# Four-layer mixture-of-experts network: three groups enter the last layer first, inverse roots on VectorE, unread products on TensorE

### Which function is being tuned?

```python
x = x + _L0_xattn_ref(_layernorm(x), ctx, ctx, ...)      # gated decay attention, 64 (batch, head) pairs
x = x + _L0_ffn_ref(_layernorm(x), ...)                  # 32 experts, top 4, capacity, shared expert
x = x + _L1_xattn_ref(ctx, _layernorm(x), ...)           # below
x = x + _L1_ffn_ref(_layernorm(x), ...)                  # below

# _L1_xattn_ref: dcwhz is a long convolution of ctx, independent of x
xr = _ffn(x, g1, be1, W1a, b1a, W1b, b1b)                # "A": layernorm, silu(y @ W1 + b1) @ W2 + b2, + x
y  = xr * dcwhz
y  = _ffn(y, g2, be2, W2a, b2a, W2b, b2b)                # "B"
# _layernorm: (x - m) * rsqrt(v + EPS) * g + b

# _L1_ffn_ref: every token goes through all 8 experts (256 -> 1024 -> 256)
router_probs = softmax(x @ w_router)
gate_weights = softmax(x @ w_gating / 0.1)
h = silu(x @ w_gate) * (x @ w_up);  expert_out = h @ w_down
cw = router_probs * gate_weights
cw = cw / (sum(cw) + 1e-09)
out = sum over experts of expert_out * cw
```

### What does the change do?

Four things: (1) `spare` issues matmuls whose results nobody reads, in bf16, 128x128 by 384 columns, at ten places; (2) `spreads`/`root`/`scales` with GpSimd's power become one `scales` with a first guess from the exponent bits and three Newton steps on VectorE, and `add_residual` waits for another semaphore; (3) the last layer's logits come straight from the tokens as stationary operand, for 12 tiles first and for 4 tiles later, and the fourth group is transposed within the first expert steps; (4) ScalarE's split of the first expert's weights comes earlier. The first 16 expert steps are written out instead of being the loop's first pass.

```diff
-            def spreads(kind, g):
+            def scales(kind, g):
...
                 last = dve.tensor_scalar(vA[:, 0, r], mv[:, r, 1], EPS, None, ALU.add)
+                j = 1 + "ABL".index(kind)
+                v, y, u, o = vA[:, 0, r], scl[:, j, r], u8[:, 0, :], ofs[:, j, r]
+                m = mv[:, r, 0]
                 if kind == "A":
                     last = dve.tensor_scalar(vA[:, 1, r], mv[:, r, 1], 1.0 + EPS, EPS * EPS, ALU.mult, ALU.add)
-                last.then_inc(spread[kind], 1)
-                dve.wait_ge(spread[kind], g + 1)
-
-            def scales(kind, g):
-
-                r = slice(4 * g, 4 * g + 4)
-                dve.wait_ge(rooted[kind], g + 1)
...
+                    v, y, u, o = vA[:, 0:2, r], scl[:, 0:2, r], u8[:, :, :], ofs[:, 0:2, r]
+                    m = m.unsqueeze(1).to_broadcast([P, 2, 4])
+                link(last)
+                link(dve.tensor_scalar(y.bitcast(I32), v.bitcast(I32), -0.5, 1597463007.0, ALU.mult, ALU.add))
+                for _ in range(3):
+                    link(dve.tensor_tensor(u, y, y, ALU.mult))
+                    link(dve.scalar_tensor_tensor(u, u, -0.5, v, ALU.mult, ALU.mult))
+                    link(dve.scalar_tensor_tensor(y, u, 1.5, y, ALU.add, ALU.mult))
+                dve.scalar_tensor_tensor(o, m, -1.0, y, ALU.mult, ALU.mult).then_inc(scaled[kind], 1)
                 dve.wait_ge(scaled[kind], g + 1)
...
+            router_shift(5, 0, 12, 1)
+            router_weights(0, 12, 1)
...
                     expert_low(it, local)
+                    if first and local == 0:
+                        turned_low("L", 3, bank=6)
+                    if first and local == 1:
+                        router_shift(6, 12, 4, 2)
+                    if first and local == 2:
+                        router_weights(12, 4, 2)
...
             def add_residual(g):
 
-                pool.wait_ge(block_added, 4 * g + 4)
+                pool.wait_ge(scaled["B"], g + 1)
...
-            for n in range(6):
+            for n in range(14):
                 gather(n)
-            pool.wait_ge(half_set, 1)
-            root("A", 0)
-            for n in range(6, 10):
+            add_residual(0)
+            for n in range(14, 16):
                 gather(n)
-            root("A", 1)
...
+            for g in range(1, 4):
+                add_residual(g)
             split_low(U_L1, 1)
...
+            def spare(bank, count):
+
+                for _ in range(count):
+                    pe.matmul(ps[:, bank, 0:384], idb[:, :], maskT[:, :], start=True, stop=True)
...
             last.then_inc(gates_done, 1)
+            pe.wait_ge(id2_done, 1)
+            spare(6, 42)
             pe.wait_ge(rows_done, 1)
...
             last.then_inc(rowsT_done, 1)
+            spare(6, 10)
...
             last.then_inc(pos1_done, 1)
+            spare(3, 36)
             pe.wait_ge(pos1_silu, 1)
...
             last.then_inc(pos2_done, 1)
+            spare(3, 30)
             pe.wait_ge(filt_done, 1)
...
             last.then_inc(filtF_done, 1)
+            spare(4, 8)
             pe.wait_ge(filtF_copied, 1)
...
             pe.wait_ge(zlin_copied, B)
+            spare(5, 220)
...
             pe.matmul(ps[:, 5, :], tri[:, 1, :], rhs, start=True, stop=True).then_inc(counts_done, 1)
+            spare(7, 80)
             pe.wait_ge(xT_copied, 8)
...
-            def turn(kind, g):
+            def turn(kind, g, idle=0, bank=2):
...
+                pe.wait_ge(xT_low, 8 + 2 * i)
+                spare(bank, idle)
                 pe.wait_ge(normed[kind], 4 * g + 4)
                 for c in range(2):
-                    pe.wait_ge(xT_low, 8 + 2 * (i - 1) + c + 1 if i else 8)
...
-            turn("A", 0)
+            turn("A", 0, 130)
...
-            turn("A", 1)
+            turn("A", 1, 16)
             block("A", 1, ("B", 0))
-            block("B", 0, ("A", 2))
+            block("B", 0, ("A", 2, 16))
...
-            block("B", 3, None, ("L", 1))
-            turn("L", 2)
-            turn("L", 3)
-            pe.wait_ge(evac_done, 4 * M_L1)
-            pe.wait_ge(xT_low, 32)
-            logits(3, 1, wg1H, wg1L, 16)
+            block("B", 3, ("L", 2), ("L", 1))
+
+            def router_logits(bank, first, count):
+
+                for n in range(first, first + count):
+                    o = ps[:, bank, (n - first) * 32:(n - first) * 32 + 32]
+                    for k in range(2):
+                        pe.matmul(o, xTH[:, k, n * P:(n + 1) * P], wg1HL[:, :, k, :], start=k == 0, stop=False, skip_group_check=True)
+                        last = pe.matmul(o[:, 0:16], xTL[:, k, n * P:(n + 1) * P], wg1H[:, k, :], start=False, stop=k == 1,
+                                         skip_group_check=True)
+                last.then_inc(logits_done, 1)
+
+            pe.wait_ge(evac_done, 4 * (M_L1 - 1))
+            pe.wait_ge(xT_low, 8 + 2 * len(TURNS) - 2)
+            router_logits(5, 0, 12)
...
             expert_up(0, 0)
             expert_up(0, 1)
-            pe.wait_ge(cw_done, 1)
-            with pe.Fori(0, N_L1 // 2 - 1) as it:
+            pe.wait_ge(evac_done, 4 * M_L1)
+            turn("L", 3, bank=6)
+            expert_up(0, 2)
+            pe.wait_ge(logits_read, 1)
+            expert_down(0, 0)
+            expert_up(0, 3)
+            pe.wait_ge(xT_low, 8 + 2 * len(TURNS))
+            router_logits(6, 12, 4)
+            expert_down(0, 1)
+            expert_up(0, 4)
+            pe.wait_ge(logits_read, 2)
+            expert_down(0, 2)
...
+            with pe.Fori(1, N_L1 // 2 - 1) as it:
                 experts(it, False)
```

More of the change, by code:

```diff
@@ L118, in build @@
         wg1 = at("wg1", [P, 2, 16])
-        wg1H = at("wg1H", [P, 2, 16], F32R)
-        wg1L = at("wg1L", [P, 2, 16], F32R)
+        wg1HL = at("wg1HL", [P, 2, 2, 16], F32R)
+        wg1H, wg1L = wg1HL[:, 0, :, :], wg1HL[:, 1, :, :]
         vext = at("vext", [P, NT, NH, DH + 1])
@@ L174, in build @@
         cb = at("cb", [P, 8], F32, end["ofs"])
-        half = at("half", [P, 2, 4], F32, end["cb"])
-        assert end["fH"] <= end["eS"] and end["fL0"] <= end["xn"] and end["half"] <= end["sc2"] and end["oT"] <= end["tri"]
+        u8 = at("u8", [P, 2, 4], F32, end["cb"])
+        assert end["fH"] <= end["eS"] and end["fL0"] <= end["xn"] and end["u8"] <= end["sc2"] and end["oT"] <= end["tri"]
         eHL = at("eHL", [P, RING, 2, EW], F32R, start["wS"])
@@ L299, in build @@
         bias_moved = sem("bias_moved")
-        half_set = sem("half_set")
         columns_ready = sem("columns_ready")
-        spread = {k: sem("spread" + k) for k in "ABL"}
-        rooted = {k: sem("rooted" + k) for k in "ABL"}
+        logits_read = sem("logits_read")
         scaled = {k: sem("scaled" + k) for k in "ABL"}
@@ L834, in spreads, with turned_low @@
                 last = dve.tensor_scalar(vA[:, 0, r], mv[:, r, 1], EPS, None, ALU.add)
+                j = 1 + "ABL".index(kind)
+                v, y, u, o = vA[:, 0, r], scl[:, j, r], u8[:, 0, :], ofs[:, j, r]
+                m = mv[:, r, 0]
                 if kind == "A":
                     last = dve.tensor_scalar(vA[:, 1, r], mv[:, r, 1], 1.0 + EPS, EPS * EPS, ALU.mult, ALU.add)
-                last.then_inc(spread[kind], 1)
-                dve.wait_ge(spread[kind], g + 1)
-            def scales(kind, g):
-                r = slice(4 * g, 4 * g + 4)
-                dve.wait_ge(rooted[kind], g + 1)
[L844 to L849, removed]
+                    v, y, u, o = vA[:, 0:2, r], scl[:, 0:2, r], u8[:, :, :], ofs[:, 0:2, r]
[7 more added lines that the diff above has]
+                dve.scalar_tensor_tensor(o, m, -1.0, y, ALU.mult, ALU.mult).then_inc(scaled[kind], 1)
                 dve.wait_ge(scaled[kind], g + 1)
-            def turned_low(kind, g):
+            def turned_low(kind, g, bank=2):
                 for c in range(2):
                     dve.wait_ge(xT_copied, 8 + 2 * turn(kind, g) + c + 1)
-                    dve.tensor_tensor(xTL[:, c, g * 512:(g + 1) * 512], ps[:, 2 + c, :], f32(xTH[:, c, g * 512:(g + 1) * 512]),
+                    dve.tensor_tensor(xTL[:, c, g * 512:(g + 1) * 512], ps[:, bank + c, :], f32(xTH[:, c, g * 512:(g + 1) * 512]),
                                       ALU.subtract).then_inc(xT_low, 1)
@@ L911, in _ @@
             combine(3)
-            spreads("A", 0)
             scales("A", 0)
@@ L922, in _ @@
             ffn_low("A", 0, 2)
-            spreads("A", 1)
+            scales("A", 1)
             ffn_low("A", 0, 3)
-            scales("A", 1)
             block_out("A", 0)
@@ L929, in _ @@
             gated(0)
-            spreads("B", 0)
             ffn_low("A", 1, 0)
@@ L944, in _ @@
             combine(11)
-            spreads("A", 2)
             ffn_low("B", 0, 2)
@@ L949, in _ @@
             gated(1)
-            spreads("B", 1)
+            scales("B", 1)
             turned_low("A", 2)
-            scales("B", 1)
             ffn_low("A", 2, 0)
@@ L966, in _ @@
```

(90 more changed lines are left out.)

### What does the profiler show before the change?

The page is one execution under the profiler, slowest core; times in us unless marked ns, Lnnn a source line. Parts: engine busy times, 40 slices in busy tenths (PEclk is TensorE's granted clock), DMA queues, the critical chain, the costliest instruction groups (busy, mean ns, idle before and its releaser), DMA issues.

```text
span 1943.9 us, 28641 instructions
## 1 busy us (share of the span) xinstructions
PE 1671.0 (86%) x9554; PEld 1436.7 (74%) x9554; DVE 1235.9 (64%) x2405; ACT 484.1 (25%) x824; POOL 482.1 (25%) x372
## 2 busy tenths in 40 slices
PE   4798624876988377769999999999999999999998
PEld 4797413523878366648888888888888888888887
DVE  4354388784655567646676766667676666666675
ACT  2444011221333144442122122122221212221211
POOL 1223423782772583111010101001010101011010
PEclk9898756987999679889999999999999999999999
DMA  9100000321775421000000000000000000000001
GB/s 373 39 1 12 17 0 30 136 78 60 238 239 155 159 81 30 1 17 34 16 33 16 19 29 16 32 16 32 16 32 16 32 16 18 31 16 32 16 0 44
DMA packets 53806, 105.99 MB, mean 55 GB/s; under 512 B 6512, under 2 KB 37808, under 8 KB 53744
## 3 DMA queue, kind: packets, MB, share of 16 engines
q1 hardware_dynamic: 21488, 63.21, 9.4%
q10 hardware_dynamic: 26112, 25.17, 4.2%
q0 software_dynamic: 6144, 16.79, 2.7%
HBM read 69.50 MB, written 35.65 MB: 54 GB/s over the span
## 4 chain that ended last, share of the span: by engine, by line
PE 76%; DVE 10%; issue 5%; POOL 3%; DMA 3%; ACT 2%; SPq 1%; ACTq 0%; POOLq 0%; DVEq 0%
PE ps L1717 37%; PE ps L1733 19%; PE ps L1811 3%; PE ps L1771 2%; DMA xl<-slots_in 2%; POOL yg L1518 2%; PE ps L1610 2%; PE ps L1830 1%; PE ps L1791 1%; DVE st L473 1%; PE ps L1666 1%; PE ps L1611 1%; PE ps L1690 1%; POOL ya L1518 1%; PE ps L1907 1%
## 5 line engine op out<-in xcount | busy, mean ns | idle before, releaser
L1717 PE MATMUL ps<-xTH,wH 128*128 128x512 f32 x1024 | 401.7, 392 | 0.0
L1717 PE MATMUL ps<-xTH,wL 128*128 128x512 f32 x1024 | 401.5, 392 | 0.0
L1717 PE MATMUL ps<-xTL,wH 128*128 128x512 f32 x1024 | 398.4, 389 | 0.0
L1176 ACT ACTIVATE sg<-ps 128x512 f32<-128x512 f32 x264 | 158.1, 599 | 905.1 <-PE ps L1717 905.0
L1038 DVE TENSOR_TENSOR hF<-sg,ps 128x512 f32<-128x512 f32 x256 | 175.8, 687 | 306.1 <-ACT sg L1176 306.1
L1468 POOL TENSOR_TENSOR wL<-wS,wH 128x1536 fp32r<-128x1536 f32 x32 | 112.4, 3513 | 923.0 <-ACT wH L1171 923.0
L1733 PE MATMUL ps<-wL,hH 128*128 128x256 f32 x1024 | 289.8, 283 | 0.0
L1733 PE MATMUL ps<-wH,hL 128*128 128x256 f32 x1024 | 289.7, 283 | 0.0
L1733 PE MATMUL ps<-wH,hH 128*128 128x256 f32 x1024 | 288.5, 282 | 0.5 <-DVE hL L1047 0.5
L1047 DVE TENSOR_TENSOR hL<-hF,hH 128x512 fp32r<-128x512 f32 x256 | 258.0, 1008 | 0.1
L1717 PEld LDWEIGHTS ps<-xTL,wH 128*128 128x128 f32 x1024 | 192.4, 188 | 41.9
(11 more groups left out here) (360 smaller groups left out, 2546.0 us busy)
## 6 DMA issues: line engine op xcount, KB each, us to landing
wS<-in_w SPq DMA_DIRECT2D x32, 768.0 KB, 4.3
slots_in<-qM SPq DMA_DIRECT2D x16, 768.0 KB, 14.5
eS<-in_wr SPq DMA_DIRECT2D x32, 384.0 KB, 3.9
xl<-slots_in ACTq DMA_DIRECT2D x48, 256.0 KB, 3.1
slots_out<-yo ACTq DMA_DIRECT2D x48, 256.0 KB, 3.4
x<-in_x SPq DMA_DIRECT2D x1, 2048.0 KB, 8.8
cx<-in_ctx SPq DMA_DIRECT2D x1, 2048.0 KB, 14.4
out<-x SPq DMA_DIRECT2D x4, 512.0 KB, 2.9
```

Of the source, the lines that this page charges most:

```text
L1176: act.activation(sg[:, b, :], ps[:, b, :], ACT.Silu).then_inc(silu_done, 1)
L1717: last = pe.matmul(ps[:, 2 * half + b, :], piece(w, s, slot, col, P), v[:, k, g * 512:(g + 1) * 512], start=q == 0, stop=q == 5)
```

### What were the times without the change?

| | us |
|---|---|
| median of 3 (lowest, highest) | 1949.14 (1946.05, 1950.02) |
| the profiled execution, its time | 1945.72 |
| its span | 1943.9 |
| TensorE busy in the span | 1671.0 (86%) |
| VectorE busy | 1235.9 (64%) |
| mean granted TensorE clock (1 is 2.4 GHz) | 0.926 |
| longest wait before the first block's transposes (L1867) | 31.6 |
| longest wait before the transposes of L1679 | 38.0 |
| bf16 matmul, 128x128 by 384 columns (L1615), on the chain at clock 1.00 | 0.16 |
| shortest offset instruction of four columns (L849) | 0.15 |
| gap from start to start of the gathers on GpSimd (L1518) | 1.3 |
| last down product of the dense stage ends at | 842.58 |
| first down product of the last layer starts at | 876.24 |

### What did the forecast say?

TensorE was taken to carry the span, with three kinds of stretch where it waits: before the experts, the dense blocks, the last layer's entry. 1949 - 18 (unread products) - 12 (Newton roots) - 15 (entry) = 1904 us, range 1888 to 1921.

### Faster or slower?

The edit saved 1.6% of the run time.

| us | before | after |
|---|---|---|
| median of 4 (lowest, highest) | 1947.60 (1944.79, 1950.02) | 1916.74 (1914.17, 1918.83) |
| the profiled execution's span | 1943.9 | 1913.6 |
| mean granted clock | 0.926 | 0.963 |

The ratio is 0.9841, with a 95% interval of 0.9821 to 0.9862: 30.9 us less by the medians. The forecast was 1904 (1888 to 1921): the right direction, inside the range, but 45 us were expected.

What follows compares the result with a forecast made beforehand.

Steps and rivals of the forecast that it cites:

- Unread products, forecast -18: In TensorE's waits before the experts and in the dense stage: unread matmuls bring the higher clock to following work, -18 us.
- about 11 us back: Two filter products, 24 and 32 matmuls: from 12.69 and 10.02 us to 4.8 and 6.4 at 0.20 us each.
- The projection behind them, the first attention heads and the transposes and logits give an estimated 7 more: Work besides the two filter products, up to the dense stage's logits: estimated 7 us more from the unread products.
- Newton roots, forecast -12: Late chain and GpSimd's queue: VectorE Newton steps replace GpSimd powers; -12 us after VectorE's 24 us of added work eats part.
- The root itself: On VectorE: about ten dependent instructions, 0.20 us each with the gap between two, 2.0 us per root.
- early roots no longer stand behind gathers: On GpSimd's queue: early roots no longer wait behind gathers of 1.3 us each.
- 1 to 2 us per root: Late chain: gain from replacing a GpSimd power and an offset that took 2.32 us, where its shortest took 0.15.
- Entry, forecast -15 net: Entry to the last layer: first down product at about 860 instead of 876.24 us, 1 or 2 given back; -15 us.
- some 14 us: Entry: VectorE adds the last block, normalises group four and weights twelve tiles, some 14 us from 845, before the first down.
- The rival: Unread products begin at the lower clock, 0.32 us each: 220 take 70 us, 130 take 42; about 1960 us; slower, chance 0.03.

### Why the direction was right and the gain too large

The measured 30.9 us have three causes of like size, each taken away alone. Unread products before the experts keep TensorE at 2.4 GHz for the filter's and the projection's products: without any unread product the kernel took 9.3 us more, and its first stage is that of before (463.3 us; 463.5 before, 448.7 with them). The last layer begins with three groups: with the old entry put back, and ScalarE's weight split left at its new place, the kernel took 12.3 us more, and the gap from the last dense product to the first down product was 31.8 us instead of 17.8. And VectorE no longer waits for GpSimd's powers among the gathers, nor for its additions: with the roots and the residual's addition put back into GpSimd's old order the kernel took 8.9 us more. By the ratios to the kernel before, run beside each, the three are 10.7, 11.3 and 12.7.

The forecast was 45 us. Of the 14 that did not come, 7 are the unread products' term, 2 the entry's, and up to 3 the roots'; the routed experts' stage, 5.0 longer in the profile after, may hold the rest. The range held because it was wide enough for all of them.

**Unread products, forecast -18.** The mechanism was right where a wait of 2 to 9 us is followed by dense TensorE work that everything waits for: the two filter products went from 12.69 and 10.02 us to 6.62 and 7.16. Each step was sized too large. The forecast had these two products at 0.20 us a matmul, 4.8 and 6.4 us, and about 11 us back; at the granted 1.00 they took 0.28 and 0.22 us a matmul and gave 8.9 back. "The projection behind them, the first attention heads and the transposes and logits give an estimated 7 more": 5.9 came, 2.7 of them up to the first filter product (0.9 of that scatter that stands there before any unread product), 0.8 in VectorE's piece between the two products, 1.7 in the projection and 0.6 behind it. And nothing was charged for the dense stage. The logits took 7.13 us after and 7.05 before; with the groups of 220, 80, 130, 16 and 16 left out the kernel took 1911.1 us beside 1944.4 of before, no slower than the changed one (ratio 0.9844 against 0.9841). The 220 end and are followed by transposes that wait for VectorE's rows one by one; TensorE is busy 1.6 of 5 us there, and from 265 us on, in the transposes right ahead of the logits, the granted clock is 0.50 again. The 130 end at 665, the rows come at 671, the first ups run at 0.50 at 675. And the groups of 16 sit on the chain, 2.87 us ahead of A1's transposes. In all, in these two profiles, the unread products cost 3.6 us in the dense stage (193.7 us from the last routed product to the last dense one with them, 190.1 without), so the term is about -11, and the kernel without them lost 9.3.

Nor is the gain certain in each run: the first filter product took 6.62 us in the changed kernel and 11.38 in the one with the old entry and the early split, whose code is the same up to there. The Trainium skill, "TensorE: Matmul & The Clock Gate", section "What's actually happening", says that the lower clock is the default, that activity releases it, and that the number of slow matmuls varies from run to run. These two traces agree.

**Newton roots, forecast -12.** The root itself was sized right: 2.2 us from the end of the variance to the end of the offset, for 2.0. For the whole term the times leave 8.9 to 12.7 us with the roots back on GpSimd, and the stages give 9.2, so 12 is somewhat large or right. That early roots no longer stand behind gathers held: with the roots back it took 3.7 us more up to the first block's transposes. What the forecast had otherwise is where it comes from. It took 1 to 2 us per root, from an offset of 2.32 us, and did not say why an instruction of 0.15 us took 2.32. Of the twelve offsets before, only five were long: four of 2.3 us, which began together with GpSimd's 2.4 us addition of the residual, and one of 3.3 us, beside its weight split. The other seven took 0.15 to 0.17. Four of the five stand on the chain before, and with the roots back they were 9.5 us of it beyond their 0.16. Moving the root off GpSimd, and the addition behind the offset, freed them; but the power itself took 1.0 to 2.2 us and the Newton root takes 2.2, and on the blocks' chain powers and offsets were some 18 us with the roots back, Newton steps and offsets some 17 without. Whether the addition's later start alone would have brought the gain, with the powers kept, was not tried and stays open. Between the blocks the chain now runs more through VectorE: its share of the chain rose from 10% to 13%, and was 11% with the roots back on GpSimd.

With the roots back on GpSimd, the longest held offset ran from 816.78 to 820.03 and GpSimd's split from 816.52 to 820.01. With the old entry and the late split put back, a 0.69 us subtraction was held for 2.88 us in the same way. The Trainium skill, "SBUF — State Buffer", section "Who interferes with whom", says that a VectorE instruction with two SBUF inputs contends with a GpSimd instruction that reads SBUF, and that the later one blocks until the first is done. The traces agree.

**Entry, forecast -15 net.** Near in size: 33.5 us became 17.8, and 2.5 came back in the first steps, 1.7 of them the fourth group's narrow logits and 0.5 a wait. Net -13.2. The path was another one, so the nearness is partly luck. The forecast had the first down product wait for VectorE, "some 14 us" of adding, normalising and weighting; VectorE was through 12 us behind the last dense product, and TensorE's own queue set the time, 17.7 us of logits (5.8), two ups (8.20), transposes (0.87) and a third up (2.77) without a wait. Two things were not in the forecast. Within the narrow logits of three groups the clock fell to its lower level, and the two ups behind them took 8.20 us instead of 5.50; and ScalarE's early split, a small line of the change, is worth 5 us of the dense stage once the roots have left GpSimd (159.1 us with the late split, 153.8 with the early one).

**The rival**, that unread products start at the lower clock and double, did not come: the 220 ran at 0.16 us and fitted into their wait, and the 130 took 23 us and ended 6 before the rows came. On a small scale it did, in the 36 (7.54 us, 0.21 each, begun at the lower clock) and in the first 16 (2.87 us, 0.18 each), which overran their waits.

**The rest.** The routed experts' stage took 174.3 us in the profile after and 169.3 before, in unchanged code; over eight profiles it lay between 165.5 and 174.3. TensorE waits for DMA loads there, 10.4 us in the longest case and 2.0 in the case of 167.3. Whether the change moves it at all stays open.

### What carries over to other kernels?

Filler on a waiting TensorE paid here only where dense work of that engine followed directly and was what the rest waited for; where the followers themselves waited for another engine, the clock fell before they mattered, and where the filler overran its wait it was work on the chain. Size it by the wait's length and check what the stretch behind it was granted. When a queue is emptied, look at what moves forward in it: a long GpSimd piece that starts earlier can land on a short VectorE instruction on the path, so place it with the others. And when a tiny instruction sometimes takes fifteen times its usual time, look at what the other engine runs beside it before deciding what to move. A stage that was waiting for all of its inputs is worth starting with those that are there.

### What did the runs show of the hardware?

- TensorE's clock fell while the engine was never idle: after 4.6 us of back-to-back matmuls of 32 and 16 columns the pitch went from 0.11 to 0.21 us, and the 512-column matmuls behind them took 0.63 instead of 0.39 us until 836.8. In all five profiles that have these logits the clock fell within them or at their end, and the two ups behind took 7.07 to 8.27 us, not 5.50.
- The same unread products, in the same place, left the product behind them at 2.4 GHz in five profiles (6.62 us) and not in a sixth (11.38 us). They make the higher clock likely, not certain.
- In these profiles a VectorE instruction with two operands in SBUF, begun while GpSimd ran one with two, ended with it or behind it: offsets of four columns took 2.3 us beside GpSimd's 2.4 us addition and 3.2 to 3.3 us beside its 3.4 to 3.5 us split, and 0.15 to 0.17 us otherwise.
